# Cross-attention on one core: transposes moved from TensorE to DMA, query stacking through HBM, SyncE reordered

### What does this kernel compute?

```python
q = heads(x @ W_q);  k_t = heads(text @ W_k);  v_t = heads(text @ W_v)
probs_t = softmax(q @ k_t.T * Dh ** -0.5)
text_out = probs_t @ v_t
qsem = l2norm(probs_t @ text);  sem = qsem @ l2norm(ip).T
probs_ip = softmax(q @ heads(ip @ W_k_ip).T * Dh ** -0.5 + 0.5 * sem) * mask
out = (text_out + probs_ip @ heads(ip @ W_v_ip)) @ W_out + b_out + x
```

### What was edited?

- The normalised input is split in SBUF (high part on ScalarE, low part on GpSimd) and turned by one DMA of 10 blocks of 128x128 fp16 a tile. The factor 2^10 goes into the row's norm.
- The rest columns of the exponentials are split in SBUF (ScalarE, GpSimd) and turned by one DMA of 2 blocks for each group. The factor 2^14 goes into the bias of the exponential.
- The text part of the output is split (ScalarE, GpSimd) and turned by one DMA of 10 blocks; the image weights by one of 2 blocks, with a stacked table `wv_rows`, so that they take 4 matmuls of the output product and not 6.
- The main columns' transposes stay on TensorE and alternate between two PSUM banks.
- The queries go to HBM in one DMA and come back stacked in 4, where 16 copies were.
- SyncE's program is laid out group by group.

```diff
-            def transpose_x(n):                       # TensorE
-                pe.wait_ge(xhat_ready, n + 1)
-                for c in range(CC):
-                    last = nc.tensor.transpose(ps_m[:, c * P:(c + 1) * P], x_hat[:, c * P:(c + 1) * P], ident[:])
-                last.then_inc(xT_psum, 1)
-            def transpose_rest(i):                    # TensorE
-                pe.wait_ge(rest_lo, i + 1)
-                for pr in range(2):
-                    last = nc.tensor.transpose(
-                        ps[:, BANK_T + 1, pr * P // 2:(pr + 1) * P // 2].bitcast(F16),
-                        e_rest[:, pr].rearrange("p a h t -> p (a h t)"), ident16[:])
-            def transpose_out(n, queries_out=None):   # TensorE
-                for c in range(CC):
-                    nc.tensor.transpose(ps_m[:, c * P:(c + 1) * P], text[:, c * HG:(c + 1) * HG, :], ident[:])
-                nc.tensor.transpose(ps_m[:, C:C + P], p_ip, ident[:]).then_inc(oT_psum, 1)
...
+            def transpose_x(n):                       # SyncE
+                sp.wait_ge(x_lo, n + 1)
+                sp.dma_start_transpose(xT[:].rearrange("p a c s -> p (a c) s"),
+                                       x_hl[:].rearrange("p a c -> p (a c)")).then_inc(ld_xT, 16)
+            def write_queries(n, u):
+                sp.dma_start(q_back[u], q_hl).then_inc(st_q[u], 16)
             def stack_queries(n, u):
-                for hl in range(2):
-                    for j in range(HG):
-                        for k in (2 * hl, 2 * hl + 1):
-                            sp.dma_start(q_stack[32 * k:32 * k + 32, u, j, :],
-                                         q_hl[32 * j:32 * j + 32, hl, :]).then_inc(ld_qs[u], 16)
+                sp.wait_ge(st_q[u], (n - u + 2) * 8)
+                for k in range(4):
+                    sp.dma_start(q_stack[32 * k:32 * k + 32, u],
+                                 q_back[u, :, k // 2, :].rearrange("(j d) n -> d j n", j=HG)
+                                 ).then_inc(ld_qs[u], 16)
+            def transpose_rest(i, par):
+                sp.wait_ge(rest_lo, i + 1)
+                sp.dma_start_transpose(rT[:, par], e_rest[:, par].rearrange("p a n -> p (a n)")
+                                       ).then_inc(ld_rT[par], 16)
+            def transpose_text(n):
+                sp.dma_start_transpose(oT[:, 0:2 * CC], o_hl[:, 0:PIP]).then_inc(ld_text, 16)
+            def transpose_pip(n):
+                sp.dma_start_transpose(oT[:, 2 * CC:], o_hl[:, PIP:]).then_inc(ld_pip, 16)
...
             for n, u, _b, _f in tiles(sp):
...
+                for g in range(NG):
+                    if g == 0 and not before(n, 2):
+                        transpose_text(n - 2)
+                    transpose_rest(n * NG + g, (u * NG + g) % 2)
+                    if g == 0 and not before(n, 2):
+                        transpose_pip(n - 2)
...
+                    if g == 0 and not before(n, 1) and not (known(n) and n + 1 >= NT):
+                        write_queries(n + 1, 1 - u)
+                    if g == 1 and not before(n, 1) and not (known(n) and n + 1 >= NT):
                         stack_queries(n + 1, 1 - u)
+                    if g == 3 and loads_ahead(n):
+                        transpose_x(n + 2)
...
             def main_product(i, par, g, b):           # TensorE
                 pe.wait_ge(eT_hi, i + 1)
-                pe.wait_ge(rT_ready, i + 1)
...
+                pe.wait_ge(ld_rT[par], (i - par + 2) * 8)
+                for pr in range(2):
                     dst = ps[:, BANK_N + pr, 0:2 * W].rearrange("p (h w) -> p h w", h=2)[:, :, 0:WR]
...
-            def transpose_main(i, g):
-                if not (known(i) and i < 1):
-                    pe.wait_ge(eT_lo, i)
+            def transpose_main(i, par, g):
+                if not (known(i) and i < 2):
+                    pe.wait_ge(eT_lo, i - 1)
                 for j in range(HG):
-                    last = nc.tensor.transpose(ps[:, BANK_T, j * P:(j + 1) * P], e[:, g, j, TR:T], ident[:])
+                    last = nc.tensor.transpose(ps[:, BANK_T + par, j * P:(j + 1) * P], e[:, g, j, TR:T], ident[:])
...
-            def copy_rest(i, par):                    # ScalarE
-                act.wait_ge(rT_psum, i + 1)
-                copy(rT[:, par].rearrange("p a s -> p (a s)"),
-                     ps[:, BANK_T + 1, 0:P].bitcast(F16)).then_inc(rT_ready, 1)
+            def rest_high(i, par, g):
+                act.wait_ge(e_ready, i + 1)
+                copy(parts[:, :, HI], e[:, g, :, 0:32].rearrange("p (a h) t -> p a h t", a=2)).then_inc(rest_hi, 1)
...
-                nc.gpsimd.tensor_tensor(rest_up, src, up, ALU.mult).then_inc(rest_scaled, 1)
-                nc.gpsimd.tensor_tensor(e_rest[:, :, HI], src, up, ALU.mult).then_inc(rest_hi, 1)
...
+            def x_low(n):                             # GpSimd; on VectorE before
+                nc.gpsimd.tensor_tensor(x_hl[:, LO], x_hat, x_hl[:, HI], ALU.subtract).then_inc(x_lo, 1)
+            def text_low(n):                          # GpSimd
+                nc.gpsimd.tensor_tensor(o_hl[:, TXT:PIP], text.rearrange("p h d -> p (h d)"), o_hl[:, 0:TXT],
+                                        ALU.subtract).then_inc(text_lo, 1)
...
-            def out_low(n):                           # VectorE
-                dve.wait_ge(oT_hi, n + 1)
-                nc.vector.tensor_tensor(oT[:, LO], ps_m[:, 0:C + P].rearrange("p (c s) -> p c s", c=CC + 1),
-                                        oT[:, HI], ALU.subtract).then_inc(oT_lo, 1)
```

More of the change, by code:

```diff
@@ L24 @@
+import math
 from contextlib import ExitStack
@@ L166, in xattn_program @@
         e = part(P, NG, HG, T)
-        e_rest = part(P, 2, 2, 2, 32, dt=F16)
-        rest_up = part(P, 2, 2, 32)
+        e_rest = part(P, 2, 2, 2 * 2 * 32, dt=F16)
         eT = part(P, 2, 2, HG * P, dt=F16)
@@ L172, in xattn_program @@
         text = part(P, HEADS, D)
-        oT = part(P, 2, CC + 1, P, dt=F16)
+        o_hl = part(P, 2 * CC * P + 2 * P, dt=F16)
+        oT = part(P, 2 * CC + 2, P, dt=F16)
+        wv_rows = part(P, 2, B, C, dt=F16)
         x_res = part(P, 2, C)
@@ L193, in xattn_program @@
         ip_w = part(P, HEADS)
-        p_ip = part(P, P)
+        p_ip = part(P, NHN)
         (R_CTX, R_WK, R_WKI, R_WV, R_WVI, R_WQ, R_WO, KF, KIF, VF, AF, GF, G2F, WQF, WOF, C1, C2,
@@ L201, in xattn_program @@
         (N_CTX, N_WK, N_WKI, N_WV, N_WVI, N_WQ, N_WO, M0) = range(8)
+        X_UP, Q_DOWN, P_UP = 2.0 ** 10, 2.0 ** -8, 2.0 ** 14
+        TXT = CC * P
+        PIP = 2 * TXT
         def F(k):
@@ L223, in xattn_program @@
         ld_qs = [sem("ld_qs0"), sem("ld_qs1")]
+        st_q = [sem("st_q0"), sem("st_q1")]
+        q_go = sem("q_go")
         ld_res = [sem("ld_res0"), sem("ld_res1")]
@@ L227, in xattn_program @@
             sem(n) for n in ("xsq_ready", "xsq_guard", "xrn_ready", "xhat_ready", "rown_ready", "rowc_ready"))
-        xT_psum, xT_hi, xT_lo = (sem(n) for n in ("xT_psum", "xT_hi", "xT_lo"))
+        x_hi, x_lo, ld_xT, xT_go = (sem(n) for n in ("x_hi", "x_lo", "ld_xT", "xT_go"))
         q_psum, q_hi, q_lo = ([sem(n + "_0123"), sem(n + "_4")] for n in ("q_psum", "q_hi", "q_lo"))
[L231 to L235, removed]
+        scores, max_ready, bias_ready, e_ready, rest_hi, rest_lo = (
+            sem(n) for n in ("scores", "max_ready", "bias_ready", "e_ready", "rest_hi", "rest_lo"))
+        eT_psum, eT_hi, eT_lo, rT_go, prod, stats_ready, dots = (
+            sem(n) for n in ("eT_psum", "eT_hi", "eT_lo", "rT_go", "prod", "stats_ready", "dots"))
+        ld_rT = [sem("ld_rT0"), sem("ld_rT1")]
         z_link, z_ready, text_ready, nsq_ready, ninv_ready, chain = (
@@ L240, in xattn_program @@
             sem(n) for n in ("diff_ready", "eip_ready", "ipw_ready", "pip_ready", "pip_zero"))
-        oT_psum, oT_hi, oT_lo, y_psum, res_ready = (
-            sem(n) for n in ("oT_psum", "oT_hi", "oT_lo", "y_psum", "res_ready"))
+        text_hi, text_lo, pip_hi, pip_lo, oT_go, ld_text, ld_pip, ld_wv, y_psum, res_ready = (
+            sem(n) for n in ("text_hi", "text_lo", "pip_hi", "pip_lo", "oT_go", "ld_text", "ld_pip", "ld_wv",
+                             "y_psum", "res_ready"))
         y_ready = [sem("y_ready_0"), sem("y_ready_1")]
@@ L381, in _ @@
+            def transpose_pip(n):
+                sp.wait_ge(pip_lo, n + 1)
+                sp.sem_inc(oT_go, 1)
+                sp.dma_start_transpose(oT[:, 2 * CC:], o_hl[:, PIP:]).then_inc(ld_pip, 16)
             inputs_read(sp)
+            transpose_x(0)
+            write_queries(0, 0)
             stack_queries(0, 0)
+            transpose_x(1)
+            write_queries(1, 1)
             stack_queries(1, 1)
             prepared(sp)
+            for rows, half, at, part_of in ((NHN, 0, 0, HI), (P - NHN, 0, NHN, HI), (2 * NHN - P, 1, 0, HI),
+                                            (96, 1, 2 * NHN - P, LO)):
+                first = P - NHN if (half, at) == (1, 0) else 0
```

(130 more changed lines are left out.)

141 lines of the change are left out of this document (70 added, 71 removed).

### Where does the old version spend its time?

The page is one execution under the profiler, slowest core; times in us unless marked ns, Lnnn a source line. Parts: engine busy times, 40 slices in busy tenths (PEclk is TensorE's granted clock), DMA queues, the critical chain, the costliest instruction groups (busy, mean ns, idle before and its releaser), DMA issues.

```text
span 838.1 us, 25668 instructions
## 1 busy us (share of the span) xinstructions
PE 767.4 (92%) x8509; PEld 657.9 (78%) x8509; DVE 695.8 (83%) x2584; ACT 579.7 (69%) x1593; POOL 475.1 (57%) x734
## 2 busy tenths in 40 slices
PE   5995928899999999999999999999999999999884
PEld 3663727788888888888888888888888888888772
DVE  5538757898898889988889998989899989899863
ACT  1123658777777777788777777777777777787730
POOL 1211013666666666666666666666666666666652
PEclk9997969999999999999999999999999999999997
DMA  9583120222222222222222222222222222222110
GB/s 327 192 199 126 33 62 27 64 78 77 77 78 78 78 78 78 78 78 78 78 77 75 73 71 75 73 69 78 77 77 75 76 76 77 74 77 60 54 32 32
DMA packets 49892, 70.10 MB, mean 84 GB/s; under 512 B 15320, under 2 KB 31720, under 8 KB 49840
## 3 DMA queue, kind: packets, MB, share of 16 engines
q1 hardware_dynamic: 49840, 69.45, 28.0%
HBM read 36.41 MB, written 10.49 MB: 56 GB/s over the span
## 4 chain that ended last, share of the span: by engine, by line
PE 69%; DVE 9%; issue 3%; SPq 2%; ACT 2%; POOL 1%; DMA 0%; POOLq 0%; DVEq 0%; ACTq 0%
PE ps L1224 15%; PE ps L1188 15%; PE ps L1243 14%; PE ps L1259 6%; PE ps L1200 6%; DVE area L925 3%; DVE area L1004 3%; PE ps L1250 3%; PE ps L1226 3%; PE ps L1212 3%; SPq L378 2%; PE ps L1176 2%; PE ps L1266 2%; ACT area L709 1%; DVE area L760 1%
## 5 line engine op out<-in xcount | busy, mean ns | idle before, releaser
L603 ACT ACTIVATE area<-ps 128x512 f16<-128x512 f32 (+7 forms) x624 | 275.7, 465 | 151.8 <-PE ps L1259 53.6
L709 ACT ACTIVATE area<-ps,area,row_c 128x150 f32<-128x150 f32 x640 | 257.6, 495 | 1.5
L1243 PE MATMUL ps<-t_main,area 128*128 128x187 f16 x1920 | 203.0, 246 | 2.5 <-ACT area L603 1.5
L501 POOL TENSOR_TENSOR area<-area,p_up 128x128 f32<-128x128 f32 x160 | 64.2, 401 | 206.9 <-ACT area L709 203.3
L925 DVE TENSOR_REDUCE area<-ps 128x4 f32<-128x600 f32 x160 | 125.1, 782 | 54.9 <-PE ps L1200 48.1
L1243 PEld LDWEIGHTS ps<-t_main,area 128*128 128x128 f16 x1920 | 157.1, 98 | 16.6 <-issue 10.5
L943 DVE CUSTOM_DVE_ANT_0 area<-ps,area 128x150 f32<-128x150 f32 x640 | 161.0, 307 | 9.1 <-PE ps L1250 9.1
L1224 PE MATMUL ps<-wo_hl,area 128*128 128x320 f16 x960 | 162.1, 303 | 6.5 <-DVE area L1004 5.9
L764 DVE SCALAR_TENSOR_TENSOR area<-ps,area 128x512 f16<-128x512 f32 (+2 forms) x256 | 158.7, 650 | 3.3 <-ACT area L603 1.5
L1188 PE MATMUL ps<-area,wq_hl 128*128 128x128 f16 x2400 | 145.8, 220 | 3.2 <-DVE area L764 3.2
L1188 PEld LDWEIGHTS ps<-area,wq_hl 128*128 128x128 f16 x2400 | 138.1, 98 | 7.8 <-issue 3.9
(11 more groups left out here) (111 smaller groups left out, 940.9 us busy)
## 6 DMA issues: line engine op xcount, KB each, us to landing
area<-area SPq DMA_DIRECT2D x512, 40.0 KB, 1.9
x_in<-in_x SPq DMA_DIRECT2D x32, 320.0 KB, 3.0
area<-in_x SPq DMA_DIRECT2D x32, 320.0 KB, 3.3
out<-area SPq DMA_DIRECT2D x32, 320.0 KB, 2.3
area<-in_L_xattn_W_k SPq DMA_DIRECT2D x2, 1280.0 KB, 10.2
area<-in_L_xattn_W_v SPq DMA_DIRECT2D x1, 2560.0 KB, 17.7
area<-in_L_xattn_W_k_ip SPq DMA_DIRECT2D x1, 2560.0 KB, 10.1
area<-in_L_xattn_W_v_ip SPq DMA_DIRECT2D x1, 2560.0 KB, 10.4
```

What stands on the lines that cost most here:

```text
L603: return nc.scalar.activation(o, i, ACT.Copy, scale=scale)
L709: last = nc.scalar.activation(e[:, g, j, :], src, ACT.Exp, bias=s_bias[:, par, j // 2, j % 2:j % 2 + 1], scale=row_c[:, u:u + 1])
L1243: nc.tensor.matmul(ps[:, BANK_N + pr, hh * W:(hh + 1) * W], eT[:, par, e_part, j * P:(j + 1) * P], t_main[:, t_part, b, g * HG + j, :], st ...
```

### How fast was the old version?

| | us |
|---|---|
| median of 3 runs (lowest, highest) | 840.04 (837.66, 841.01) |
| the profiled execution: time, span | 839.9, 838.1 |
| TensorE busy (share of the span) | 767.4 (92%) |
| VectorE busy | 695.8 (83%) |
| ScalarE busy | 579.7 (69%) |
| GpSimd busy | 475.1 (57%) |
| DMA: moved, packets | 70.10 MB, 49892 |

### What happened to the run time?

The kernel now needs 4.2% more time.

The changed kernel takes 875.49 us (873.74 to 878.95, 4 runs), the kernel before 840.52 us: 1.0422 times as long, with a 95% interval of 1.0396 to 1.0448.

A forecast was written before the change was run, and what follows sets the result against it. TensorE was taken to bound the loop; spared 2.3 us a tile, it would leave 20.5 us a tile, saving 1.7 x 30 = 51 us, less about 3 us for the last tile: 792 us, range 765 to 870.

The forecast's parts named there:

- What TensorE and VectorE are spared: Per tile: TensorE loses 2.3 us of transposes and image matmuls (70 us in all), VectorE falls from 19.66 to 17.9 us.
- SyncE's queue: SyncE's DMA issues each tile: 8 plain DMAs and 8 transposes of together 32 blocks, transpose cost unknown; sixteen copies took 10.05 us.
- The rival of 927 us: SyncE's queue: at 0.63 us a block it needs 25 us a tile and becomes the bound; slower by over 0.5%: 0.22.
- TensorE bounds the loop: Loop over the tiles: TensorE's own matmuls are 69% of the chain, and it is busy 21.87 of 22.2 us a tile.
- The second bank for the main transposes: Main transposes on TensorE: a second PSUM bank helps to hold the expected 20.5 us a tile; no size of its own.
- The last tile, which waits for DMAs in series: End of the kernel: the last tile now waits for DMAs in series and gives back about 3 us.
- the open term: SyncE's queue, with 8 DMA transposes of together 32 blocks a tile; no row showed what a transpose by DMA costs.

### Why was the prediction wrong?

The kernel was forecast faster, 792 us, and is slower, 875.5 us. The main cause is the transposes of the rest columns by DMA. They lie inside every group's loop, between the exponentials and the dot products, and SyncE issues them in order, behind waits for less urgent things. With the rest columns turned on TensorE again (their split on GpSimd, their copy on ScalarE, one PSUM bank for the main transposes) and all else as changed, the kernel took 827.3 us, 48 us less. With the DMAs kept and two entries of SyncE's program moved (the loads that stack the queries one group later, the image weights' transpose behind the queries' store) it took 846.0 us, 29.5 us less, and no engine waited for a rest transpose any more. This second form is called the reordered kernel below. So 29.5 of the 48 us are shown to come from the order alone; of the rest, some 11 us are, by an estimate, a lower granted clock in the reordered kernel.

**What TensorE and VectorE are spared was about right.** 2.3 us a tile were forecast for TensorE, some 70 us; its busy time fell by 57 to 62 us (767.4 to 710.6 in the reordered kernel, to 705.7 in the changed one). VectorE's was forecast to fall by 1.75 us a tile, 56 us, and fell by 44. The sum priced the transposes by their weight loads, and came out somewhat high.

**SyncE's queue was taken as a sum of issue times; this is the step that failed.** The prediction counted no wait for a rest transpose at all. It set 8 plain DMAs and 32 blocks against the tile's 22 us, and asked only whether the sum fits. By issue time it fits: the transpose of two blocks takes 1.17 us of SyncE, that of ten blocks 1.35 to 1.64 us, eight of them some 10 us and the plain ones some 3 us more. The rival of 927 us, priced at 0.63 us a block, was therefore far too dear. What counts is where in its program SyncE stands still: 116.2 us in 31 waits for the image weights' low part, 53.1 us in 31 waits for the queries' store, both ahead of a rest transpose that then needs 2.3 us (median) to its landing, and 3.3 us on the chain of one tile. TensorE stood still 57 times at the product with the rest columns, 48.7 us in all. With the loads that stack the queries moved alone, the kernel took 865.0 us and that wait was 22.3 us; with both moved it was gone. The same move of the loads with the rest columns on TensorE changed nothing (828.1 against 827.3 us).

**"TensorE bounds the loop", and so what it is spared comes off the time: too strong.** The prediction read 21.87 us of busy time in a tile of 22.2 as a full engine and counted 1.7 us a tile as gain. The busy time takes each matmul to its modelled end, which hides short gaps: from 200 to 700 us, at a granted clock of 1.00, TensorE was busy for 492.87 us with 5832 matmuls, and with the image softmax left out for 494.60 us with 5934, so 1.7% more of them for 0.4% more busy time. Weight loads were 19.17 us of the same tile, and TensorE's share of the chain was 69%, not more. A tile was also taken 0.6 us too long: from scores to scores it was 21.6 us, and the window that was read 22.2. With everything but the rest columns by DMA, TensorE's busy time was 57 us below that of the kernel before, and the kernel gained 12 us. What TensorE was spared there came back as waits at the scores, 49 us more than before: for the exponentials 39.7 us where it was 10.0, and for the queries, on their new way through HBM, 21.3 us where it was 2.3. The reordered kernel, in which no engine waits for a rest transpose, gained nothing (846.0 against 840). One part of its missing gain was measured: the image softmax, a series of small VectorE steps at the end of a tile, ahead of the next maxima. Left out, it gives 37.3 us in the reordered kernel and 19.7 us in the kernel before, so about half of it lay hidden behind other work before. The other part goes with it: relieved, TensorE stands idle for some 2 us at one group's scores in many tiles, and its granted clock, 0.968 to 0.978 on average in the kernel before, is 0.946 to 0.952. The prediction named no cost of the clock; eight short stretches at 1.2 GHz between 140 us and the last tile, where the kernel before has none, are an estimated 13 us at 1.6 us each (tiles of 23.3 and 21.7 us), and with the image softmax left out there was one. How the rest of the missing gain divides is open.

**The second bank for the main transposes** was expected to help. It was never changed alone, so nothing is known of it.

**The last tile, which waits for DMAs in series, was to cost 3 us, and did not.** From the last scores to the end the changed kernel takes 34 us and the kernel before 37. The loss the prediction didn't name is in the lead-in, 5 us: the first queries start at 84.4 us, after TensorE waited 7.6 us for the input's transpose by DMA, where they started at 78.7 us. No run took this apart.

**The transposes' speed was the open term, and no fault was found with it.** The ten-block transpose of the input, 320 KB, lands after 3.4 us (median), where a plain load of 320 KB from HBM takes 3.1 us. The Trainium skill, "Advanced Engine Details and Errata", section "X-Bar Transpose (TRN2)", says that transposes by DMA are as fast as regular ones; these two medians agree within 0.3 us. The Trainium skill, "VectorE: DVE Perf Modes", section "The three transpose paths", gives 1309 ns for one 128x128 bf16 block by DMA and 390 ns by TensorE; no run here turned one block alone. Two fp16 blocks landed after 2.3 us (median) and the ten of the input after 3.4, so most of the time didn't depend on the size, and it is this time that counts for a value that a loop waits for.

### What carries over to other kernels?

A queue that issues in order has two prices: the sum of its issues, and the longest wait that stands ahead of an entry that a loop needs. List the entries in program order with what each waits for, and put nothing that waits for a round trip ahead of one that is due every few microseconds. Before counting relief on the leading engine as gain, ask which chain comes next: one that is hidden behind its work today (here the image softmax) comes out as soon as that work is gone. And look at the granted clock after each such change: a TensorE that is spared work stands idle more often, and here its granted clock was lower, too (0.946 to 0.952, where it had been 0.968 to 0.978).

### What did the hardware show beyond that?

- The time to issue a transpose depends little on its size: 1.17 us (median) for two blocks of 128x128 fp16, 1.35 us for ten of the input and 1.66 us for ten of the text part. A plain DMA of 320 KB took 0.33 to 0.5 us.
- A rest transpose moves its data in small packets. Between the changed kernel (187,938 packets, 114.78 MB) and the one with the rest columns on TensorE (141,857 packets, 104.26 MB) lie 46,081 packets and 10.52 MB for 160 transposes: 288 packets of 228 bytes on average each.
- The queries' store of 320 KB landed in 3.6 us (median) in the changed kernel and in 2.2 us in the reordered one. The store is the same, its neighbours are not. The rest transpose issued 0.6 us behind it is not the reason: with the rest columns on TensorE, the store still landed after 3.5 us. What those two kernels share is the image weights' transpose and the residual's load, 320 KB from HBM, closely ahead of the store (399.23, 400.63 and 401.20 us in the changed kernel). In the reordered one the load goes out 2.86 us ahead of the store (411.44 and 414.30 us) and the transpose behind it. Which of the two is the reason wasn't tested.
